# Attention scores computed as two 64-row matmuls into two banks, in a language-model tower kernel

### What is the reference?

```python
Q = _xpos(jnp.einsum('bsh,nhd->bnsd', X, WQ), False)      # 4 heads of 32
K = _xpos(jnp.einsum('bsh,nhd->bnsd', X, WK), True)
V = jnp.einsum('bsh,nhd->bnsd', X, WV)
A = jnp.einsum('bnsd,bntd->bnst', Q, K) * D[None]         # D: causal, decay gamma_n^(s-t)
Y = jnp.einsum('bnst,bntd->bnsd', A, V)
```

### Which lines change?

The constant `parity` marks, for `j` = 0 and 1, the rows that belong to heads of that parity. `qm` now has two copies in place of four: copy 0 keeps heads 0 and 2, copy 1 keeps heads 1 and 3. For each chunk there are two matmuls, one over rows 0 to 63 (heads 0, 1) into bank `a` and one over rows 64 to 127 (heads 2, 3) into bank `b`, of 2 x 128 columns each. A bank thus holds two heads of both chunks, and both banks' semaphore counts come in the second chunk. The matmuls with `V` wait once for both masked banks, where they waited for each chunk's own.

```diff
@@ constants
+    c[:, CONST["parity"]] = (i[:, None] // HD) % 2 == np.arange(2)[None, :]
@@ scalar: attend
                 act.activation(qkT[s][:, h].rearrange("p a c n -> p (a c n)"), bank_b(s, h), ACT.Copy)
-                for n in range(HEADS):
-                    last = act.activation(qm[s][:, h, n, :], bank_b(s, h)[:, 0:2 * P], ACT.Copy,
-                                          scale=const("heads")[:, n * HD:n * HD + 1])
+                for j in range(2):
+                    last = act.activation(qm[s][:, h, j, :], bank_b(s, h)[:, 0:2 * P], ACT.Copy,
+                                          scale=const("parity")[:, j:j + 1])
                 last.then_inc(qkT_s[s], 1)
@@ tensor: attend
                 pe.wait_ge(kv_m[s], nth(k, 2, h))
                 for i in range(2):
-                    mm(chunks((a, b)[i]), qkT[s][:, h, 1, i, :], qm[s][:, h, :, chunk(i)]).then_inc(sc_p[s], 1)
+                    for r in range(2):
+                        part = slice(64 * r, 64 * r + 64)
+                        last = mm((a, b)[r][:, i * 2 * P:(i + 1) * 2 * P].rearrange("p (j q) -> p j q", j=2),
+                                  qkT[s][part, h, 1, i, :], qm[s][part, h, 0:2, chunk(i)])
+                        if i == 1:
+                            last.then_inc(sc_p[s], 1)
                 yield 13.34
 
                 pe.wait_ge(kv_s[s], nth(k, 2, h))
+                pe.wait_ge(sc_s[s], nth(k, 4, 2 * h + 1))
                 for c in half_chunks(h):
                     i = c % 2
-                    pe.wait_ge(sc_s[s], nth(k, 4, c))
                     if c:
                         mm(a[:, chunk(i)], qkT[s][:, h, 0, i, :], kv[s][:, c - 1, :], True, False)
                     for n in range(HEADS):
-                        last = mm(a[:, i * P + n * HD:i * P + (n + 1) * HD], A[s][:, h, i, n, :],
+                        last = mm(a[:, i * P + n * HD:i * P + (n + 1) * HD], A[s][:, h, n // 2, 2 * i + n % 2, :],
                                   V[s][:, c, n * HD:(n + 1) * HD], c == 0, c == 0 or n == HEADS - 1)
```

More of the change, by code:

```diff
@@ L84 @@
     ("before", P), ("gram_scale", NG), ("gram_valid", NG), ("vocab", 1), ("token", CH), ("rank", E),
-    ("region", E), ("half", 16), ("tile", 64), ("gram_row", NG)])
+    ("region", E), ("half", 16), ("tile", 64), ("gram_row", NG),
+    ("parity", 2)])
 PARAM, PARAM_COLS = columns([
```

### What did one profiled run look like?

How to read it: one execution, slowest core, us unless ns; L and a number is a source line. 1 busy time by engine, 2 the same in 40 slices (tenths; PEclk the granted TensorE clock), 3 DMA queues, 4 the chain that set the end, 5 groups by cost and what they waited for, 6 DMA issues and landing times.

```text
span 3023.4 us, 49806 instructions
## 1 busy us (share of the span) xinstructions
PE 2681.1 (89%) x16336; PEld 2209.5 (73%) x16336; DVE 2366.4 (78%) x8090; ACT 1332.6 (44%) x3197; POOL 2085.6 (69%) x2670
## 2 busy tenths in 40 slices
PE   0599999999999999999999999999999999975775
PEld 0478778877778787878787877878787878863554
DVE  4478988888888888888888888888989898873343
ACT  0245444444444454444444444544454545532222
POOL 4778686777777776868677777777786864443666
PEclk9799998999999999999999999999999999987887
DMA  2110010000000010001000101000100100005443
GB/s 88 40 32 24 26 26 25 25 25 25 23 27 25 27 26 26 25 24 27 24 25 26 26 23 28 23 28 24 28 24 26 27 17 3 6 10 131 129 135 98
DMA packets 71868, 107.86 MB, mean 36 GB/s; under 512 B 19652, under 2 KB 46918, under 8 KB 71504
## 3 DMA queue, kind: packets, MB, share of 16 engines
q0 software_dynamic: 33792, 67.45, 8.3%
q1 hardware_dynamic: 37840, 37.44, 4.5%
HBM read 85.33 MB, written 21.57 MB: 35 GB/s over the span
## 4 chain that ended last, share of the span: by engine, by line
PE 41%; DVE 30%; POOL 16%; issue 7%; another core or an unknown queue 2%; SPq 1%; DMA 1%; ACT 1%; DVEq 0%; POOLq 0%; ACTq 0%
PE psum L1050 37%; POOL grams L537 7%; DVE side_n L847 4%; POOL gr L575 3%; DVE hid L894 3%; DVE stats L800 3%; PE psum L1069 2%; PE psum L1118 1%; POOL rstd L549 1%; DVE mom L803 1%; DVE xn L809 1%; DVE hid L870 1%; DVE qk L869 1%; DVE zp L909 1%
## 5 line engine op out<-in xcount | busy, mean ns | idle before, releaser
L537 POOL DMA_INDIRECT grams<-gram_table,idx_all x768 | 786.7, 1024 | 187.1 <-issue 178.9
L1050 PE MATMUL psum<-xT,lw 128*128 128x256 f32 x1920 | 515.5, 402 | 7.8 <-ACT xT L634 7.8
L1050 PE MATMUL psum<-V,hid 128*128 128x32 f32 x3072 | 390.6, 272 | 25.8 <-DVE hid L894 25.5
L1050 PEld LDWEIGHTS psum<-V,hid 128*128 128x128 f32 x3072 | 382.5, 196 | 32.6 <-issue 30.7
L1050 PEld LDWEIGHTS psum<-xT,lw 128*128 128x128 f32 x1920 | 360.4, 205 | 48.6 <-ACT xT L634 12.6
L1050 PE MATMUL psum<-qm,qkT 128*128 128x512 f32 x768 | 373.6, 610 | 16.0 <-DVE kv L883 9.8
L1050 PE MATMUL psum<-lw,hid 128*128 128x128 f32 x3072 | 374.9, 276 | 0.0
L1050 PEld LDWEIGHTS psum<-lw,hid 128*128 128x128 f32 x3072 | 362.5, 192 | 2.4
L669 ACT ACTIVATE hid<-psum,par 128x256 f32<-128x256 f32 x768 | 321.5, 470 | 60.6 <-PE psum L1050 47.9
L634 ACT ACTIVATE xT<-psum,par 128x256 f32<-128x256 f32 x384 | 214.3, 563 | 303.2 <-PE psum L1069 302.0
L575 POOL TENSOR_TENSOR gr<-ms,con 128x8 f32<-128x8 f32 x192 | 329.5, 1716 | 16.0
(11 more groups left out here) (170 smaller groups left out, 4964.5 us busy)
## 6 DMA issues: line engine op xcount, KB each, us to landing
grams<-expert_w SPq DMA_DIRECT2D x44, 321.0 KB
grams<-gram_table,idx_all POOLq DMA_INDIRECT x768
grams<-routed_rows SPq DMA_DIRECT2D x44, 264.0 KB
xb<-x SPq DMA_DIRECT2D x32, 128.0 KB
lw<-layer_w SPq DMA_DIRECT2D x1, 2496.0 KB, 13.1
routed_rows<-pad SPq DMA_DIRECT2D x9, 264.0 KB, 5.8
routed_rows<-row,slot POOLq DMA_INDIRECT x128
con<-consts SPq DMA_DIRECT2D x1, 1339.5 KB, 6.6
```

What stands on the lines that cost most here:

```text
L537: pool.indirect_dma_start(grams[s][:, g, c, :], None, gram_table, bass.IndirectOffsetOnAxis(ap=idx_all[:, g, at:at + 1], axis=0))\
L1050: return pe.matmul(dst, lhsT, rhs, start=start, stop=stop)
```

### What were the times without the change?

| | |
|---|---|
| time, median of 3 (lowest to highest) | 3024.96 us (3021.58 to 3027.91) |
| profiled execution: time, span | 3025.28 us, 3023.4 us |
| granted TensorE clock, mean | 0.937 |
| PE (TensorE matmul) busy | 2681.1 us, 89% |
| PEld (weight loads) busy | 2209.5 us, 73% |
| DVE (VectorE) busy | 2366.4 us, 78% |
| ACT (ScalarE) busy | 1332.6 us, 44% |
| POOL (GpSimd) busy | 2085.6 us, 69% |
| chain that ended last | PE 41%, DVE 30%, POOL 16%, issue 7% |
| masking of the scores, L894 | 384 x 0.683 us |
| A times V, matmul records | 3072; idle before them 25.8 us, 25.5 of it until L894 |

### Did it help?

New time over old: 1.0715, so slower.

| | before | after |
|---|---|---|
| time, median (lowest to highest), 8 runs each | 3027.61 us (3019.11 to 3034.4) | 3241.51 us (3235.28 to 3254.74) |
| ratio, 95% interval | | 1.0715 (1.0693 to 1.0738) |
| span of the profiled execution | 3023.4 us | 3238.9 us |
| mean granted TensorE clock | 0.937 | 0.859 |

A forecast was written before the change was run, and what follows sets the result against it. TensorE was taken to bound the main loop (busy 382 of 400 us); 65 us off its queue, counted at 60% for waits, VectorE and clock, gave 40 us and 2985 us, range 2930 to 3045.

The forecast's parts named there:

- The new block at 1.4 us: Score blocks on TensorE: 1.4 us each, 0.32 to 0.35 us less, times 192, some 65 us of its queue.
- the change between full and half rows: TensorE's score blocks: each switch between full-row and half-row matmuls costs up to 0.2 us, two per block.
- The saving passes on at 60%, 40 us: Main loop: time off a score block moves nearly everything behind it; 60% of TensorE's 65 us counted, 40 us.
- The wait for both masks: Value matmuls wait for both masks; a place already idle 0.58 us can stand half a microsecond longer.
- A longer idle can lower the clock: TensorE: longer idle can lower its granted clock, giving back some of the gain; no size of its own.
- The way to the other side: Halves don't overlap: block 1.72 + 0.3 us, 58 us more over 192; with mask waits near 3090 us; slower: chance 0.22.
- two of four masked copies: ScalarE drops two 0.49 us copies per block, 189 us in all; having slack, this only shortens the wait before scores.

### Why was the prediction wrong?

**The main cause.** The matmuls with V now wait for both masks of a score block, and no bank of scores is complete before the block's end. The point where TensorE may go on with them moved from 0.36 us to 1.46 us behind the end of the block (medians over the 192 blocks), on an engine that executes a fixed order. TensorE stands there, and its clock falls to half, a granted 0.50, behind most of the longer stops (91 of the 103 of at least 0.8 us that began at full clock). The kernel before with only this one wait took 3128.9 us, 3.6% slower than the 3019.41 us of the kernel before timed beside it. The changed kernel with the value matmuls of two heads let go after the first mask took 3095.9 us, 2.9% slower, where the whole change takes 3241.51 us, 7.15% slower. The shorter block makes the wait dearer. Alone, in the kernel before, it cost 0.6%. With the wait and the layout by pairs but long blocks on full rows the kernel was 4.3% slower, and with the score matmuls then cut to the changed kernel's block length (and two masked copies of Q in place of four) it took 3208.05 us, 6.3% slower, without any half-row score matmul.

The table has for each kernel the medians over its 192 blocks of the block's length and of the hole (end of the block to the end of the mask that frees the first value matmul), and its ratio of times. Behind them stands where the time went, as differences from the kernel before's trace in us: time in which TensorE isn't busy (span less busy), cost of the low clock (span x (1 - granted clock)), and the rest, its work at full clock.

| kernel | block | hole | ratio | not busy | low clock | work |
|---|---|---|---|---|---|---|
| before | 1.75 | 0.36 | 1 | 0 | 0 | 0 |
| before, block cut to 320 columns | 1.16 | 0.63 | 1.006 | +66 | +52 | -104 |
| changed, two heads let go early | 1.07 | 0.86 | 1.029 | +51 | +132 | -120 |
| before, one wait for both masks | 1.74 | 1.06 | 1.036 | +47 | +58 | -4 |
| changed, full rows | 1.76 | 1.09 | 1.043 | +58 | +77 | -6 |
| changed, full rows, cut block | 1.17 | 1.27 | 1.063 | +106 | +217 | -135 |
| changed, halves in the other order | 1.07 | 1.40 | 1.073 | +94 | +282 | -151 |
| changed | 1.07 | 1.46 | 1.072 | +97 | +267 | -148 |

The ratio follows the hole and not the length of the block (the last two kernels don't differ by more than the noise).

**The new block at 1.4 us: an estimate, with the saving put too low.** The prediction had the score block go from 1.72 us to 1.4 us. How far the two halves would overlap in it was the author's estimate, and no run shows the 1.4 us. Measured were 1.07 us, as a median too, with the eight records in four pairs; the two records of a pair start 7 ns apart. The block is four steps of about 0.215 us and some 0.2 us more: the first and the last step take 0.32 and 0.31 us (medians), where the ones between take 0.216. In the changed kernel with full rows the first of the eight records takes 0.246 us to the next start and the others 0.216, the last one too. For the change between full and half rows the prediction had up to 0.2 us each, twice in a block. With 1.4 us in place of 1.07 the saving was put too low, at 65 us: 0.65 us x 192 is 125 us, and the table has 148 us less work for TensorE; no run says where the rest of that comes from.

**The saving passes on at 60%, 40 us: this is the step that failed.** The prediction said that "time taken off a score block moves nearly everything behind it". It doesn't. What stands behind a score block are masks on VectorE, which is busy 343 of 400 us itself and works in a fixed order. With the score block of the kernel before cut from 1.75 to 1.16 us (medians) and nothing else changed, the kernel took 3036.61 us against 3016.93 us: 104 us less work gave 66 us more idle time and 52 us more cost of the clock. The pass-through of a shorter block alone is none. In the changed kernel, where the prediction expected the waits, VectorE and the clock together to take back 25 us of 65, idle time and low clock took 364 us (97 and 267) against 148 us of work saved.

**The wait for both masks: seen, and mis-sized.** The prediction named one place where TensorE already stood for a mask and let it grow by half a microsecond. It should have compared, for the typical block, the end of the block with the end of the mask that TensorE then needs: a median of 0.36 us before, 1.46 us after. The shorter block and the second mask add up in this difference, which the prediction never formed. The wait alone cost 109 us, where the prediction's 25 us had to cover the wait, VectorE and the clock.

**A longer idle can lower the clock: named, with no number.** It is the largest term: 267 us of 364 us that were lost. In the changed kernel a stop of 1.31 us for a mask was followed by more than 6 us at a granted clock of 0.50 with TensorE busy all through, and 109 of the 192 blocks have a stop of at least 0.8 us behind them, where the kernel before has 16. Of such stops that began at full clock, 91 of 103 had the clock fall in them or in the 3 us behind them; where the longest stop was under 0.4 us, 5 of 61. Here the clock fell behind a stop of 1.31 us, and the longest stop for a mask between 300 and 2600 us was 1.5 us.

**The way to the other side** was to be halves that don't overlap. They do overlap (1.07 us a block, 1.76 us with full rows), and the kernel is slower all the same. ScalarE lost two of four masked copies; the prediction added up their durations to 189 us, but copies overlap (768 of 492 ns are 378 us, and ScalarE is busy 301.9 us with them), and ScalarE is busy 139 us less. No run tests what that alone is worth.

**What stays open.** The total of the idle time doesn't give the clock. With two heads let go early TensorE stands about as long (+51 us) as in the changed kernel with full rows (+58 us), but the low clock costs it 132 us, not 77. The changed kernel against the one with full rows and a block as short: 7.15% against 6.3% slower, 267 against 217 us for the clock, though less idle. Half-row matmuls that of themselves hold the clock lower would fit, with about 50 us. But the idle time is also cut up differently: stops of at least 0.8 us stand behind 71 blocks with two heads let go early and behind 53 with full rows, behind 109 in the changed kernel and 95 with full rows and a block as short. With full rows and a block as short, the clock fell at 73 of 93 such stops, and the low clock cost 217 us with no half row in the scores, where it cost the changed kernel 267. Whether half rows add to it is not shown: the moment at which the first bank is complete differs as well, and no run separates the two. Half rows with the kernel before's layout and its wait for each chunk were not run.

### What carries over to other kernels?

Where an engine executes a fixed order, a shorter piece of work is worth only what stands ready behind it: measure in the trace from the end of the piece to the moment its consumer's result is back, and see what fills that hole (here a block cut from 1.75 to 1.16 us left the kernel 0.6% slower). A change of layout that makes the first result complete only with the last one costs the overlap of the two engines, and that can outweigh the faster matmul (here the wait alone cost 3.6%). On TensorE, price each new stop with the microseconds of half clock that follow it (here more than 6 behind a stop of 1.31 us). In this change the low clock cost nearly three times as much as the idle time itself (267 us against 97).

### What did the runs show of the hardware that was not expected?

By the starts of their records, the two row halves of TensorE each run through their own matmuls. With the four matmuls issued half by half (chunk 0 and 1 on rows 0 to 63, then chunk 0 and 1 on rows 64 to 127) the starts of the eight records, as medians over the 192 blocks, lie at 0, 13, 320, 333, 536, 549, 752 and 765 ns; with the halves alternating, at 0, 7, 320, 327, 536, 543, 752 and 759 ns. A record doesn't name its half. Full-row records of the same width stand 0.215 us apart or more, so a pair that starts within 13 ns is taken to be one record of each half. Then a matmul on the second half starts beside one on the first half that was issued two matmuls ahead of it, and in both orders the two records that carry the semaphore are the last pair, in all 192 blocks. So with the order by halves the starts did not follow the program's order: the second of the four matmuls has its semaphore on a record of the last pair (752 and 765 ns), beside the last matmul's. In this kernel a bank that is to be ready early can therefore not be had by issuing its half first.
